# Cross-attention and routed FFN: constant rows by memset on VectorE, stacks pair by pair, large zero fills, filler products on TensorE

### Which function is being tuned?

```python
x = x + xattn(layernorm(x), ctx, ctx, Wq, bq, Wk, bk, Wv, bv, Wo, bo)
# xattn: q,k,v projections; scores = q k^T / sqrt(8); softmax; times v; Wo
n = layernorm(x)
top1 = argmax(softmax(n @ router_w + router_b))
y_i = (a * sigmoid(g)) @ w2[i] + b2[i]      # a, g = split(n @ w1[i] + b1[i])
x = x + y_top1
```

### What does the change do?

The constant rows are written by two memsets of VectorE over the whole of qk_all, ahead of its other work; the stacks then overwrite six of each eight rows. SyncE issues three zero fills of four tiles each, then the stacks of pairs 0 to 4 with a zero fill after each of the first three, and the stacks of pairs 5 to 7 in six slots, three transfers in each. The middle part is made by GpSimd instead of ScalarE. Four staging buffers replace two, with VectorE staging up to three pairs ahead. TensorE runs 14 products of ones at its start, before its first wait for constants.

```diff
+EARLY = 5
+EMPTIES = (TILES + 3) // 4
-        staged = [sb(f"staged{u}", [128, 2, D]) for u in range(2)]
+        staged = [sb(f"staged{u}", [128, 2, D]) for u in range(4)]
-        unused = sb("unused", [2 * HD, 2, 2 * S], bf16)
@@ SyncE
-            def stack(pair):
+            def stack(pair, lo=0, hi=len(PRODUCTS)):
                 sp.wait_ge(parts_ok, pair + 1)
                 both = parts(pair).rearrange("k q a t -> k (q a) t")
-                for r, (of_q, of_k) in enumerate(PRODUCTS):
+                for r in range(lo, hi):
+                    of_q, of_k = PRODUCTS[r]
-            def empty_tile(j):
-                sp.dma_start(tiles_dram[j * S:(j + 1) * S, :], empty[:, :]).then_inc(tiles_empty, 16)
-
+            def empty_tiles(n):
+                lo, hi = 4 * n, min(4 * n + 4, TILES)
+                sp.dma_start(tiles_dram[lo * S:hi * S, :].rearrange("(j t) w -> t j w", t=S),
+                             empty[:, :].unsqueeze(1).to_broadcast([128, hi - lo, WIDTH])).then_inc(tiles_empty, 16)
+
+            sp.wait_ge(consts, 1)
+            for n in range(3):
+                empty_tiles(n)
             sp.wait_ge(unused_ok, 1)
-            for r in range(EXTRA, STEP):
-                for pair in range(PAIRS):
-                    sp.dma_start(qk_all[r::STEP, pair, :, :, :].rearrange("k i q t -> k i (q t)"),
-                                 unused[:, :, :].rearrange("k q t -> k (q t)").unsqueeze(1).to_broadcast(
-                                     [2 * HD, HALF, 4 * S])).then_inc(unused_in, 16)
-            for pair in range(PAIRS - 1):
+            for pair in range(EARLY):
                 stack(pair)
+                if 3 + pair < EMPTIES:
+                    empty_tiles(3 + pair)
@@ SyncE, slot_fn
                 if nxt:
                     load_max(b, 0)
-                if b == -1:
-                    stack(PAIRS - 1)
+                pair, part = EARLY + (b + 1) // 2, (b + 1) % 2 * 3
+                if pair < PAIRS:
+                    stack(pair, part, part + 1)
                 if nxt:
                     load_max(b, 1)
-                if -1 <= b <= 4:
-                    for j in range(4 * (b + 1), min(4 * (b + 2), TILES)):
-                        empty_tile(j)
+                if pair < PAIRS:
+                    stack(pair, part + 1, part + 3)
+                if b == 6:
+                    sp.wait_ge(qk_in[PAIRS - 1], 16 * len(PRODUCTS))
@@ GpSimd
+            g.memset(ones_bf[:, :], 1.0).then_inc(ones_ready, 1)
-            g.memset(unused[:, 0, :], 0.0)
-            g.memset(unused[:, 1, :], -1.0).then_inc(unused_ok, 1)
+            rstd_of_x(1)                # after the memsets, before below
+            for k in range(2, B // FIRST):
+                rstd_of_x(k)
             def low(pair):
-                pool.wait_ge(mid_ok, pair + 1)
-                g.tensor_tensor(parts(pair)[:, :, 2, :], resid[pair % 2][:, :, :], parts(pair)[:, :, 1, :],
-                                ALU.subtract).then_inc(parts_ok, 1)
+                mid, res = parts(pair)[:, :, 1, :], resid[pair % 2][:, :, :]
+                pool.wait_ge(resid_ok, pair + 1)
+                g.tensor_copy(mid, res)
+                pool.drain()
+                g.tensor_tensor(parts(pair)[:, :, 2, :], res, mid, ALU.subtract).then_inc(parts_ok, 1)
             for pair in range(PAIRS):
-                if pair + 1 < B // FIRST:
-                    rstd_of_x(pair + 1)
                 low(pair)
@@ ScalarE: mid(pair) and its calls are gone
@@ VectorE
             def stage(pair):
-                wait(dve, T_mm, pair - 1)
+                wait(dve, T_mm, pair - 3)
             def front():
+                words = qk_all[:, :, :, :, :].rearrange("k p i q t -> k (p i) (q t)").bitcast(u32)
+                v.memset(words[:, :, 0:S], 0)
+                v.memset(words[:, :, S:2 * S], 0xBF80BF80).then_inc(unused_ok, 1)
                 statistics(0)
...
-                for pair in range(PAIRS):
+                statistics(2)
+                stage(2)
+                residue(0)
+                stage(3)
+                statistics(3)
+                for pair in range(1, PAIRS):
+                    if pair + 3 < PAIRS:
+                        stage(pair + 3)
                     residue(pair)
-                    if pair + 2 < PAIRS:
-                        stage(pair + 2)
-                    if pair in (1, 3):
-                        statistics(pair // 2 + 2)
@@ TensorE
+            pe.wait_ge(ones_ready, 1)
+            for _ in range(14):
+                t.matmul(bank[6][:, :], ones_bf[:, :], ones_bf[:, :].unsqueeze(1).to_broadcast([128, 4, S]),
+                         start=True, stop=True)
             pe.wait_ge(consts, 1)
...
-            pe.wait_ge(unused_in, 16 * 2 * PAIRS)
             slot(slot_fn, -1)
```

More of the change, by code:

```diff
@@ L174, in xattn_ffn @@
         in_x_first, in_x_rest, in_ctx, in_w, in_ffn, in_ctx_rest = sem("in_x_first"), sem("in_x_rest"), sem("in_ctx"), sem("in_w"), sem("in_ffn"), sem("in_ctx_rest")
-        consts = sem("consts")
+        consts, ones_ready = sem("consts"), sem("ones_ready")
         x_var, x_rstd = sem("x_var"), sem("x_rstd")
@@ L179, in xattn_ffn @@
         P_mm, V_mm = sem("P_mm"), sem("V_mm")
-        high_ok, resid_ok, mid_ok, parts_ok, v_ok = (
-            sem(n) for n in ("high_ok", "resid_ok", "mid_ok", "parts_ok", "v_ok"))
+        high_ok, resid_ok, parts_ok, v_ok = (
+            sem(n) for n in ("high_ok", "resid_ok", "parts_ok", "v_ok"))
         step_done, places_found = sem("step_done"), sem("places_found")
         qk_in = [sem(f"qk_in{p}") for p in range(PAIRS)]
-        unused_ok, unused_in = sem("unused_ok"), sem("unused_in")
+        unused_ok = sem("unused_ok")
         max_in = [sem("max_in0"), sem("max_in1")]
@@ L385, in rstd_of_x @@
                 g.tensor_tensor(rstd1[:, lo:hi], var1[:, lo:hi], power[:, lo:hi], ALU.pow).then_inc(x_rstd, 1)
-            g.memset(unused[:, 0, :], 0.0)
-            g.memset(unused[:, 1, :], -1.0).then_inc(unused_ok, 1)
             rstd_of_x(0)
-            g.memset(ones_bf[:, :], 1.0)
             g.memset(eps[:, :], EPS)
@@ L424, in scatter_rows @@
                 if q == 0:
-                    pool.wait_ge(tiles_empty, 16 * TILES)
+                    pool.wait_ge(tiles_empty, 16 * EMPTIES)
                 for k in range(2):
@@ L509, in keep_v @@
                        bank[6 + pair % 2][:, 0:2 * D]).then_inc(v_ok, 1)
-            def mid(pair):
-                act.wait_ge(resid_ok, pair + 1)
-                a.copy(parts(pair)[:, :, 1, :], resid[pair % 2][:, :, :]).then_inc(mid_ok, 1)
             def front():
@@ L521, in front @@
                     keep_v(pair)
-                    if pair:
-                        mid(pair - 1)
-                mid(PAIRS - 1)
             def slot_fn(b, p, u, c, now, nxt, prev, prev2, route):
@@ L622, in stage @@
                     b = 2 * pair + k
-                    last = v.tensor_scalar(staged[pair % 2][:, k, :], x_all[:, b, :], mv1[:, b, 0:1], rstd1[:, b:b + 1],
+                    last = v.tensor_scalar(staged[pair % 4][:, k, :], x_all[:, b, :], mv1[:, b, 0:1], rstd1[:, b:b + 1],
                                            ALU.subtract, ALU.mult)
@@ L798, in transposes @@
                 for k in range(2):
-                    last = t.transpose(bank[u][:, k * S:(k + 1) * S], staged[u][:, k, :], ident[:, :])
+                    last = t.transpose(bank[u][:, k * S:(k + 1) * S], staged[pair % 4][:, k, :], ident[:, :])
                 last.then_inc(T_mm, 1)
```

### What does the profiler show before the change?

The page is one execution under the profiler, slowest core; times in us unless marked ns, Lnnn a source line. Parts: engine busy times, 40 slices in busy tenths (PEclk is TensorE's granted clock), DMA queues, the critical chain, the costliest instruction groups (busy, mean ns, idle before and its releaser), DMA issues.

```text
span 291.1 us, 6843 instructions
## 1 busy us (share of the span) xinstructions
PE 199.3 (68%) x1981; PEld 155.2 (53%) x1981; DVE 145.0 (50%) x541; ACT 127.7 (44%) x326; POOL 129.1 (44%) x378
## 2 busy tenths in 40 slices
PE   0755631024887785967877697841789999999981
PEld 0544520012555553645554465531369999999971
DVE  2663372011465766667657558245134655656460
ACT  2366450012455455454445444422056566675640
POOL 3542360000011446565646557666333555565542
PEclk9999785555577779597759757555699999999996
DMA  6988877764222211242324334210231222221000
GB/s 155 239 93 94 147 176 197 197 150 126 77 74 77 77 57 40 98 129 104 109 82 126 132 112 147 75 37 16 76 92 48 65 73 68 59 69 60 24 7 2
DMA packets 33429, 27.56 MB, mean 95 GB/s; under 512 B 3811, under 2 KB 31332, under 8 KB 33392
## 3 DMA queue, kind: packets, MB, share of 16 engines
q1 hardware_dynamic: 31600, 23.58, 31.9%
q0 software_dynamic: 1504, 3.17, 3.1%
q10 hardware_dynamic: 288, 0.37, 0.8%
HBM read 12.32 MB, written 6.66 MB: 65 GB/s over the span
## 4 chain that ended last, share of the span: by engine, by line
PE 35%; POOL 15%; issue 13%; SPq 11%; DVE 10%; ACT 5%; POOLq 3%; DMA 3%; DVEq 2%; ACTq 1%
SPq L307 10%; PE bank L982 6%; PE scores L966 4%; PE bank L861 4%; DVE rowmax L658 4%; POOL tile_rows L427 4%; PE scoresT L966 3%; PE scores L975 3%; PE scoresT L975 3%; POOL rstd L438 2%; PE scores L840 2%; PE bank L928 2%; PE bank L925 2%; DVEq L681 1%; POOLq L284 1%
## 5 line engine op out<-in xcount | busy, mean ns | idle before, releaser
L658 DVE TENSOR_REDUCE rowmax<-scores 128x8 f32<-128x1024 f32 x32 | 39.0, 1220 | 38.2 <-PE scores L840 38.2
L530 ACT ACTIVATE probsT<-scoresT 128x1024 f32<-128x1024 f32 x32 | 32.7, 1023 | 28.6 <-PE scoresT L850 28.3
L477 POOL DMA_INDIRECT out<-final,numbers x23 | 22.6, 984 | 30.4 <-DVE final L778 29.7
L436 POOL TENSOR_TENSOR var<-mv,eps 128x1 f32<-128x1 f32 x16 | 3.0, 190 | 67.3 <-DVE mv L683 67.2
L850 PE MATMUL scoresT<-qk_all 64*128 64x128 bf16 x256 | 16.8, 268 | 21.6 <-DMA qk_all<-maxT 21.6
L861 PE MATMUL bank<-probsT,vpad 128*32 128x128 f32 x512 | 29.6, 370 | 2.0 <-ACT probsT L530 1.8
L536 ACT COPY maxT<-bank 24x128 bf16<-24x128 bf16 x32 | 8.2, 255 | 49.7 <-PE bank L889 49.7
L982 PE MATMUL bank<-w_sb,ctx_all 128*128 x184 | 25.5, 281 | 1.8 <-DVE final L778 1.2
L982 PEld LDWEIGHTS bank<-w_sb,ctx_all 128*128 128x128 f32 x184 | 22.3, 191 | 3.6 <-issue 2.6
L850 PEld LDWEIGHTS scoresT<-qk_all 64*128 64x128 bf16 x256 | 10.8, 119 | 25.1 <-DMA qk_all<-maxT 18.7
L769 DVE SCALAR_TENSOR_TENSOR ctx_all<-scores,columns_sb,sig 128x128 f32<-128x128 f32 x48 | 13.6, 345 | 18.9 <-ACT sig L596 18.9
(11 more groups left out here) (171 smaller groups left out, 482.1 us busy)
## 6 DMA issues: line engine op xcount, KB each, us to landing
qk_all<-w_sb SPq DMA_DIRECT2D x48, 128.0 KB, 3.0
w_sb<-w SPq DMA_DIRECT2D x8, 512.0 KB, 3.4
tile_rows<-empty SPq DMA_DIRECT2D x23, 129.0 KB, 2.7
got<-tile_rows SPq DMA_DIRECT2D x23, 129.0 KB, 2.0
qk_all<-unused SPq DMA_DIRECT2D x16, 128.0 KB, 5.6
w_sb<-w SPq DMA_DIRECT2D x8, 256.0 KB, 3.8
qk_all<-maxT SPq DMA_DIRECT2D x64, 3.0 KB
x_all<-x SPq DMA_DIRECT2D x1, 768.0 KB, 8.6
```

Of the source, the lines that this page charges most:

```text
L477: g.indirect_dma_start(out, bass.IndirectOffsetOnAxis(numbers[k][:, :], 0), final[k][:, :], None, bounds_check=TOKENS - 1, oob_is_err=Fals ...
L530: a.activation(probsT[g][:, :, :, :].rearrange("k h j q -> k (h j q)"), scoresT[:, :, :].rearrange("k h q -> k (h q)"), ACT.Exp, scale=flo ...
L658: v.tensor_reduce(rowmax[w][:, g, :, 0, :], scores[:, :, :].rearrange("t h (j k) -> t h j k", j=QUAD), X, ALU.max).then_inc(max_ok, 1)
```

### How fast was the old version?

| what | value |
|---|---|
| time, median of 3 runs | 292.35 us (291.8 to 293.2) |
| the profiled execution's own time | 293.14 us |
| its span | 291.1 us |
| TensorE busy, share of the span | 199.3 us, 68% |
| VectorE | 145.0 us, 50% |
| ScalarE | 127.7 us, 44% |
| GpSimd | 129.1 us, 44% |
| longest line of the chain that ended last | SPq L307, 10% |

### What did the forecast say?

SyncE's queue was taken to bound the kernel where the change acts. First maxima 9 us sooner (51 instead of 60.3 us), plus about 2 us from the last pair's transfers, gave 281 us, range 274 to 289.

### Did it help?

Change in run time: -3.6%.

The changed kernel takes 282.48 us (median of 4 runs, 278.98 to 285.81) against 292.08 us before, a ratio of 0.9636 (95% interval 0.9529 to 0.9742). Some runs fall into a slower state at a lower clock: the medians are over all runs, the ratios over the others alone, each against the kernel before measured alongside. The profiled execution took 281.9 us, with a span of 280.2 us, 10.9 us less than before.

What follows compares the result with a forecast made beforehand.

Steps and rivals of the forecast that it cites:

- The mechanism: SyncE's in-order queue: attention batches start at about 62 us because the first maxima go out behind fills and stack transfers.
- 12 of the 42 stack transfers: SyncE's queue: 12 of 42 leave the part before the maxima; the remaining 30, at 0.73 us each, take 22 us.
- About 0.53 ns a word, 9 us in all: Head of VectorE: its two fills of 8,192 words per partition cost 9 us in all, at 0.53 ns a word.
- I put that at 26 us: First pair's parts: whole at 26 us, after VectorE's fills, three further groups of statistics and GpSimd's copy.
- The first maxima at 51 us, 9 us sooner: SyncE's queue: the first batch's maxima can go at 51 instead of 60.3 us, 9 us sooner.
- The length of the queue's work: SyncE's queue from 26 us: 30 transfers, 22 us, and three zero fills at 1 us each make 25 us.
- Taking the constant rows off the queue: SyncE's queue, 6.83 to 29.67 us: the sixteen fills of the constant rows leave it, 22.8 us.
- About 2 us more: Slots: the last pair's transfers now spread over slots, which gains about 2 us more.
- the zero fills only as a cost ahead of the maxima: SyncE's queue ahead of the maxima: three large zero fills are added, an estimated 1 us each.
- The 14 filler products: TensorE's start: counted as nothing, since TensorE waits there in either kernel.
- The strongest way to the slower side: VectorE's fills, GpSimd and slots: delays spend the gain and the time is 295 us; chance of slower overall 0.08.
- three conditions: VectorE's fills take 14 to 17 us, hold GpSimd up as well, and stacks within slots delay every early batch's maxima.

### Why the time was right and two of its terms were wrong

The forecast was 281 us, the kernel takes 282.5 us. The mechanism held, that the attention batches start when SyncE's queue has issued what stands ahead of its load of the first batch's row maxima (the first maxima, below). The prediction named two things that leave this part of the queue: the DMAs that fill the constant rows, 22.8 us, and 12 of the 42 stack transfers, which copy the parts of q and k into place. **The main cause of the gain is that twelve of the 42 stack transfers were moved out of that queue's first part, behind the first maxima, into later slots.** Two runs show it from both sides. With that part alone put into the kernel before, the time was 284.5 us, a ratio of 0.977 (0.970 to 0.984). With all of the change but that part, it was 292.5 us, a ratio of 0.997 (0.992 to 1.003): no gain. The twelve transfers were worth 8.06 us on the first maxima (63.65 against 55.59 us). The rest of the change adds at most some 1.3%, at the edge of what these runs can tell: the intervals overlap (0.970 to 0.984 with the stacks split alone, 0.953 to 0.974 with the whole change), and the profiled executions of both have a span of 280.2 us.

- *"About 0.53 ns a word, 9 us in all" for the two fills of the constant rows on VectorE: mis-sized by a factor of two.* The rate was the slope between a row of 2 words in 169 ns and a copy of 512 words in 439 ns, and neither is a fill. A fill of 8,192 words took 8.54 us, 1.04 ns a word, 17.1 us for both. The Trainium skill, "VectorE: DVE Perf Modes", section "Zero memsets can be issued as uint32 (trn2)", says that a memset takes one cycle per element whatever its type; the page's clock is 0.96 GHz, so 8,192 elements would be an estimated 8.53 us, and the trace agrees with 8.54 us.
- *"I put that at 26 us" for the first pair's parts: 32.1 us.* The 8 us by which the fills were longer are more than all of it; the steps behind them took some 2 us less than forecast. With the constant rows by DMA again these parts were ready at 19.8 us. The queue had nothing left to issue from 11.8 to 32.2 us.
- *The first maxima at 51 us, 9 us sooner: they went at 55.6 us, 4.7 us sooner.* The length of the queue's work was forecast well, 25 us against 23.3 us (32.21 to 55.55 us); its start was not.
- *Taking the constant rows off the queue was named first, as 22.8 us less for it. It moved the start of the stacks the wrong way*, from 29.7 to 32.2 us. With the rows by DMA again and all else changed, the kernel took 286.0 us (0.978, 0.971 to 0.986), and the first maxima went 4.1 us later. But three zero fills of the DRAM table stand ahead of the rows in that run and hold the queue for 4.9 us, more than the difference. With the rows by DMA, the stacks split and no zero fills ahead, the first maxima went at 51.7 us, 3.9 us sooner than in the changed kernel, and with the stacks split and the zero fills in the slots the time was the same with the rows by DMA (284.5 us) and with them on VectorE along with the rest of the change (284.2 us). So the move of the rows shows no gain of its own: it took 22.8 us off the queue, and VectorE's fills made the queue wait about as long.
- *"About 2 us more" in the slots (one per batch), from the last pair's transfers: 6.2 us, since a second term was left out.* From the first maxima to the first experts' weights the time fell from 60.2 to 54.0 us. The forecast had the zero fills only as a cost ahead of the maxima and left out that 23 of them leave the slots. With the zero fills back in the slots the stretch was 57.2 us, and TensorE's waits for later maxima rose from 0.4 to 5.4 us. With the stacks split alone, the zero fills still in the slots, it was 57.5 us, 2.6 us less than before, which is near the forecast's 2 us; but with the old order of stacks put back into the changed kernel, and so the last pair's six transfers between the first two loads of maxima, it was 54.4 us, hardly longer. The 4 us missing here and the 4 us too many on the first maxima cancelled by luck; that is why the sum came out.
- *The zero fills are nearly neutral all the same.* In the changed kernel they cost 2.2 us ahead of the first maxima (53.4 against 55.6 us) and save 3.2 us in the slots. In the kernel before, with the queue full of constant rows, moving them alone made it 297.6 us, 2.3% slower (1.7 to 3.0%).
- *The 14 filler products at TensorE's start counted as nothing: right.* Without them the kernel took 282.8 us.
- *The strongest way to the slower side, 295 us, had two of its three conditions met, and yet its price was not due.* The two fills took 17 us in all, and GpSimd was held up as well: its first constants ended at 2.38 us, and then it waited 16.9 us for VectorE's statistics. The third condition, that the stacks in the slots delay the maxima, was not met: with three transfers in each of six slots TensorE waited 0.4 us for later maxima. And the delay at the start fell into time that the queue had gained from the fills that left it.

One thing stays open. In the slots TensorE's time goes with its granted clock. The kernels with zero fills in the slots had a granted clock of 0.67 to 0.69 over the stretch and TensorE was busy for 41 to 42 us of it, the others had 0.74 to 0.79 and 37 to 39 us. The clock stood at 0.50, the lower of its two levels (1.2 and 2.4 GHz), until 12 us after the first maxima in the changed kernel, and until 21 us after them in the kernel before and in the changed kernel with the zero fills in the slots; in the kernel before with the stacks split it rose after 13 us and fell back at 17. TensorE's idle time in the stretch hardly differs (18.0 us before, 16.7 after, 16.0 with the zero fills back): 4.9 of the 6.2 us, and all of the 3.2 us that the zero fills cost, are the same products taking longer at the lower clock. That the waits for later maxima keep the clock down is likely but not shown. Each stretch was profiled once, and the kernel without filler products differs by 1.8 us in it from the changed one. From the kernel before, the split of the stacks (2.6 us) and the zero fills leaving the slots (3.4 us) nearly add up to the 6.2 us; in the changed kernel, undoing the one costs 0.4 us and undoing the other 3.2 us. Why the split is worth less there stays open.

### What carries over to other kernels?

Ahead of the first consumer, count what one in-order DMA queue must issue, transfer by transfer, and put behind that consumer whatever it doesn't need yet: here 12 transfers of 0.65 us were worth more than the 22.8 us of fills that left the queue, because the engine that took the fills over delayed what the queue had to send next. Work that is taken off a queue pays only if the queue then has something that is ready; ask what delays the first item, and whether the engine that took the work over is that delay. Small transfers behind each step of a loop can hold up the next step's loads (here 5.4 us of waits against 0.4), and moving them ahead is worth it only where the queue is free: in the idle part of this queue three zero fills cost nothing, on the full queue of the kernel before all six cost more than they gave back.

### What did the runs show of the hardware?

A fill of 8,192 words on VectorE ran at 1.04 ns a word where a copy of 512 words took 439 ns, 0.86 ns a word with all that is fixed in it. The fill's own record showed only 6.88 us of its 8.54 us; its length is read from the ends of two in a row.

The zero fill of four tiles (516 KB) held SyncE's queue for 0.61 us where it stood between stacks, that of one tile (129 KB) for 0.42 us in the median in the kernel before, and four of them in a row there for 1.9 us, so large fills took less than a third of the queue's time for the same bytes. Three large ones in a row at the start held it for 4.71 us, though, with the input loads still under way.

TensorE's granted clock read 1.00 up to 22 us in the kernel without filler products, in which the engine had done nothing but two transposes. Windows of that kernel, and then of the changed one, 8 to 29 us (stretch, length, busy time of TensorE, its weight loads, VectorE, ScalarE and GpSimd with their instructions, granted clock, share of the DMA engines, GB/s):

```profile
8.00:15.00 7.00, 0.66 (x2) 0.29 (x2) 5.35 (x2) 0.00 (x0) 0.00 (x0) 1.00 1.13 317
15.00:22.00 7.00, 0.00 (x0) 0.00 (x0) 5.51 (x12) 0.00 (x0) 2.58 (x14) 1.00 0.23 67
22.00:29.00 7.00, 6.77 (x36) 6.17 (x37) 6.64 (x37) 4.79 (x11) 3.58 (x12) 1.00 0.00 0
```
```profile
8.00:15.00 7.00, 0.41 (x2) 0.20 (x2) 5.34 (x2) 0.00 (x0) 0.00 (x0) 0.61 1.12 315
15.00:22.00 7.00, 0.00 (x0) 0.00 (x0) 5.51 (x12) 0.00 (x0) 2.58 (x14) 0.50 0.22 65
22.00:29.00 7.00, 6.77 (x33) 6.30 (x34) 6.64 (x37) 4.18 (x10) 3.56 (x12) 0.67 0.00 0
```

Its first products were nonetheless slow, as the timeline of the kernel without filler products shows:

```profile
23.99 1.06 PE L813 MATMUL scoresT<-stagedT,columns_sb 128*128 128x256 f32 x2
24.85 0.68 PE L813 MATMUL bank<-stagedT,columns_sb 128*128 128x256 f32 x2
```

The first pair of products of 256 columns took 1.06 us, as the changed kernel's did at a granted clock of 0.50, and a like pair took 0.60 us at 26.4 us. So a clock of 1.00 on record, ahead of the engine's first work and through it, was not the speed of that work. The Trainium skill, "TensorE: Matmul & The Clock Gate", section "Part 1: The HAM clock gate (the "warmup" mystery)", calls the lower level the default from which activity releases the engine; the durations agree with it, the recorded clock does not. And 14 filler products from 1.05 to 6.77 us bought nothing: TensorE idled from 8.5 to 22.2 us behind VectorE's fills, and the clock on record had fallen to 0.50 by then.
